# Running sums by a triangular matmul, and small operations moved between engines, in a fused attention, mixture-of-experts and convolution block

**Trace summary.** How to read it: one execution, slowest core, us unless ns; L and a number is a source line. 1 busy time by engine, 2 the same in 40 slices (tenths; PEclk the granted TensorE clock), 3 DMA queues, 4 the chain that set the end, 5 groups by cost and what they waited for, 6 DMA issues and landing times. The chain is left out here.

```text
span 1011.3 us, 15729 instructions
## 1 busy us (share of the span) xinstructions
PE 780.9 (77%) x5256; PEld 618.3 (61%) x5264; DVE 654.9 (65%) x1544; ACT 320.9 (32%) x688; POOL 634.8 (63%) x508
## 2 busy tenths in 40 slices
PE   4767562499999993687887878768681599999993
PEld 3656451499999993332443434334241599999993
DVE  4777776457555542589999999999872245555541
ACT  1322110244444441313423324232221344444440
POOL 5236777168777775214566777677555468777874
PEclk9977555699999997779787977888765699999997
DMA  9993121245444434540422505144103244444434
GB/s 201 222 219 91 58 66 55 69 71 96 88 85 83 84 30 87 114 94 0 105 73 60 117 14 115 37 90 98 40 26 99 64 85 85 85 83 83 85 32 104
DMA packets 106242, 85.87 MB, mean 85 GB/s; under 512 B 12544, under 2 KB 89728, under 8 KB 106112
## 3 DMA queue, kind: packets, MB, share of 16 engines
q1 hardware_dynamic: 79040, 66.02, 27.7%
q0 software_dynamic: 27136, 19.02, 14.0%
HBM read 47.72 MB, written 39.39 MB: 86 GB/s over the span
## 5 line engine op out<-in xcount | busy, mean ns | idle before, releaser
L558 POOL DMA_INDIRECT resid<-yb,send_at x160 | 251.4, 1571 | 91.9 <-DVE yb L1073 48.5
L1393 PE MATMUL bank<-xbT_hi,w_lo 128*128 128x256 f32 x640 | 195.3, 305 | 5.1 <-DVE xbT_lo L1054 4.9
L1395 PE MATMUL bank<-xbT_hi,w_hi 128*128 128x256 f32 x640 | 181.8, 284 | 0.0
L1394 PE MATMUL bank<-xbT_lo,w_hi 128*128 128x256 f32 x640 | 181.7, 284 | 0.0
L1063 DVE TENSOR_TENSOR hid<-silu_g,bank 128x512 f32<-128x512 f32 x160 | 109.9, 687 | 93.4 <-PE bank L1395 66.8
L1195 DVE TENSOR_TENSOR arena_w<-taps,arena 128x2048 f32<-128x2048 f32 x64 | 156.8, 2453 | 10.1 <-PE bank L1535 4.9
L1418 PE MATMUL bank<-w_sb,hid 128*128 128x128 f32 x1280 | 155.6, 275 | 0.0
L729 ACT ACTIVATE silu_g<-bank 128x512 f32<-128x512 f32 x160 | 94.1, 588 | 177.1 <-PE bank L1395 177.0
L1418 PEld LDWEIGHTS bank<-w_sb,hid 128*128 128x128 f32 x1280 | 149.8, 192 | 0.0
L520 POOL DMA_INDIRECT slots<-xf,scatter_at x64 | 102.4, 1600 | 59.5 <-DVE scatter_at L1046 38.2
L1393 PEld LDWEIGHTS bank<-xbT_hi,w_lo 128*128 128x128 f32 x640 | 122.9, 192 | 7.3 <-DVE xbT_lo L1054 5.7
(11 more groups left out here) (172 smaller groups left out, 1237.7 us busy)
## 6 DMA issues: line engine op xcount, KB each, us to landing
taps<-ci_pad SPq DMA_DIRECT2D x56, 257.5 KB, 5.7
slots<-arena_w SPq DMA_DIRECT2D x16, 650.0 KB, 13.0
xb<-slots SPq DMA_DIRECT2D x16, 650.0 KB, 6.7
w_sb<-w12T SPq DMA_DIRECT2D x16, 512.0 KB, 3.9
w_sb<-w3T SPq DMA_DIRECT2D x16, 256.0 KB, 4.3
resid<-X SPq DMA_DIRECT2D x16, 256.0 KB, 2.3
resid<-yb,send_at POOLq DMA_INDIRECT x160, 3.3
taps<-ci_pad SPq DMA_DIRECT2D x8, 257.0 KB, 8.0
```

What stands on the lines that cost most here:

```text
L558: eng.indirect_dma_start(resid[r], bass.IndirectOffsetOnAxis(send_at[b][:, t:t + 1], 0), yb[b][:, t, :], None, compute_op=ALU.add).then_in ...
L1393: eng.matmul(to, ws[1], xs[0], start=True, stop=False)
L1394: eng.matmul(to, ws[0], xs[1], start=False, stop=False)
L1395: return eng.matmul(to, ws[0], xs[0], start=False, stop=True)
```

**Starting point.**

| what | before |
|---|---|
| median of three runs | 1013.99 us |
| profiled execution | 1013.07 us |
| its span | 1011.3 us |
| PE busy, matmul | 780.9 us (77%) |
| VectorE (DVE) busy | 654.9 us (65%) |
| GpSimd (POOL) busy | 634.8 us (63%) |
| ScalarE (ACT) busy | 320.9 us (32%) |

**Computes.**

```python
x = x + attn_a(layernorm(x))
x = x + ffn(layernorm(x))
x = x + attn_b(layernorm(x))
x = x + ffn(layernorm(x))

def attn_b(x):                      # the convolution: 16 heads of 8 channels, 31 taps
    avg = cumsum(x, axis=1) / arange(1, l + 1)[None, :, None]
    ci = by_head(avg)
    dyn, gate = split(ci @ W_pe + b_pe)
    w = softmax(stt + sigmoid(gate) * dyn)
    out = sum(w[..., k] * padded(ci)[:, k:k + l] for k in range(31))
    v = out @ W_fc.T + x
    return (v - mean(v)) / sqrt(var(v) + eps) * gamma + beta

def ffn(x):                         # routing
    top_v, top_i = top_k(x @ router_w.T, 2)
    ev = exp(top_v - max(top_v))
    top_p = ev / (sum(ev) + 1e-12)
    ...
```

**Patch.** Four things are altered. The transposes of z become four matmuls by a triangle of ones widened with ones, so that PSUM holds the sums within a group; one VectorE operation adds the sum carried from the group before and multiplies by the inverse counts, and a second keeps the carry. The negated means are made on GpSimd, between the power and the shift. Epsilon is added to the variance as a second tensor, not as a constant. In the second routing, the denominator of the weights is made on ScalarE after its exponential, and the reciprocal is written straight to its column.

```diff
@@ gpsimd, constants
-            eng.memset(ones_f[:, :], 1.0)
+            eng.memset(up_to[:, :], 1.0).then_inc(s["rooted"], 1)
+            eng.wait_ge(s["rooted"], 1 + SEED)
+            eng.affine_select(out=up_to[:, 0:P], in_=up_to[:, 0:P], compare_op=ALU.is_ge, fill=0.0,
+                              base=0, pattern=[[1, P]], channel_multiplier=-1)
             eng.memset(minus_half[:, :], -0.5)
+            for n, value in (("a", LN_EPS), ("r", LN_EPS * LN_EPS), ("z", LN_EPS), ("v", CONV_EPS)):
+                eng.memset(eps[n][:, :], value)
@@ gpsimd, scale_shift
                 eng.tensor_tensor(rstd[norm][:, :], var_eps[norm][:, :], minus_half[:, :],
                                   ALU.pow).then_inc(s["rooted"], 1)
-                roots[0] += 1
+                eng.tensor_scalar(neg_mean[norm][:, :], mv[norm][:, :, 0], -1.0, None, ALU.mult).then_inc(s["rooted"], 1)
+                roots[0] += 2
                 eng.wait_ge(s["rooted"], roots[0] + SEED)
@@ scalar, gap_exp
-                eng.activation(e_gap[:, :], gap[:, :], ACT.Exp).then_inc(s["gap_exp"], 1)
+                if r == 0:
+                    eng.activation(e_gap[:, :], gap[:, :], ACT.Exp).then_inc(s["gap_exp"], 1)
+                else:
+                    eng.activation(e_gap[:, :], gap[:, :], ACT.Exp).then_inc(s["e_gap_late"], 1)
+                    eng.wait_ge(s["e_gap_late"], i * GPB + q + 1)
+                    eng.activation(den[:, :], e_gap[:, :], ACT.Identity, bias=one[:, 0:1]).then_inc(s["gap_exp"], 1)
@@ vector, moments
-                eng.tensor_scalar(neg_mean[norm][:, :], mv[norm][:, :, 0], -1.0, None, ALU.mult)
-                eng.tensor_scalar(var_eps[norm][:, :], mv[norm][:, :, 1], scale, eps, ALU.mult, ALU.add)\
-                   .then_inc(s[f"var_{norm}"], 1)
+                if norm == "r":
+                    ins = eng.scalar_tensor_tensor(var_eps[norm][:, :], mv[norm][:, :, 1], 1.0 + LN_EPS, eps[norm][:, :],
+                                                   ALU.mult, ALU.add)
+                else:
+                    ins = eng.tensor_tensor(var_eps[norm][:, :], mv[norm][:, :, 1], eps[norm][:, :], ALU.add)
+                ins.then_inc(s[f"var_{norm}"], 1)
@@ vector, weigh
-                chain(eng.tensor_scalar(den[:, :], e_gap[:, :], 1.0, 1e-12, ALU.add, ALU.add))
-                chain(eng.reciprocal(prob[:, :], den[:, :]))
-                eng.tensor_copy(xf[p][:, :, WEIGHT], prob[:, :])
-                eng.tensor_tensor(xf_twin[p][:, :, WEIGHT], e_gap[:, :], prob[:, :], ALU.mult)
+                if r == 0:
+                    chain(eng.tensor_scalar(den[:, :], e_gap[:, :], 1.0, 1e-12, ALU.add, ALU.add))
+                chain(eng.reciprocal(xf[p][:, :, WEIGHT], den[:, :]))
+                eng.tensor_tensor(xf_twin[p][:, :, WEIGHT], e_gap[:, :], xf[p][:, :, WEIGHT], ALU.mult)
@@ vector, means
-                chain(eng.tensor_tensor_scan(cum[p][:, :], ones_f[:, :], bank[7][:, :],
-                                             0.0 if q == 0 else cum[1 - p][:, GN - 1:GN], ALU.mult, ALU.add))
-
+                past = 0.0 if q == 0 else carry[1 - p][:, 0:1]
+                if q + 1 < GPB:
+                    chain(eng.tensor_scalar(carry[p][:, :], bank[7][:, GN - 1:GN], past, None, ALU.add))
                 eng.wait_ge(s["dyn_ready"], tile(i, q, GT - 1) - 2 * GT)
                 eng.wait_ge(ci_stored[p], half(i, q, 0, 1) - 16)
-                eng.tensor_tensor(ci[p][:, :], cum[p][:, :], inv_count[:, GN * q:GN * (q + 1)], ALU.mult)\
-                   .then_inc(s["ci_ready"], 1)
+                eng.scalar_tensor_tensor(ci[p][:, :], bank[7][:, :], past, inv_count[:, GN * q:GN * (q + 1)],
+                                         ALU.add, ALU.mult).then_inc(s["ci_ready"], 1)
@@ tensor, turn_z
-                    mm = eng.transpose(bank[7][:, P * j:P * (j + 1)], z[(i * GPB + q) % 3][:, j, :], ident[:, :])
+                    mm = eng.matmul(bank[7][:, P * j:GN], z[(i * GPB + q) % 3][:, j, :], up_to[:, 0:GN - P * j],
+                                    start=(j == 0), stop=(j == GT - 1))
```

More of the change, by code:

```diff
@@ L81, in hybrid_block @@
         ones = sb("ones", [P, GN], bf16)
-        ones_f = sb("ones_f", [P, GN])
+        up_to = sb("up_to", [P, GN])
         same_head = sb("same_head", [P, H])
@@ L86, in hybrid_block @@
         minus_half = sb("minus_half", [P, GT])
+        one = sb("one", [P, 1])
         iota_e = sb("iota_e", [P, E])
@@ L107, in hybrid_block @@
         X = sb("X", [P, NT, C])
+        eps = {n: sb(f"eps_{n}", [P, GT]) for n in "arzv"}
         stats, mv, var_eps, rstd, neg_mean, shift = (
@@ L188, in hybrid_block @@
         den = sb("den", [P, GT])
-        prob = sb("prob", [P, GT])
         w12_sb = two("w12_sb", [P, 2 * F])
@@ L199, in hybrid_block @@
         z = [sb(f"z{n}", [P, GT, C]) for n in range(3)]
-        cum = two("cum", [P, GN])
+        carry = two("carry", [P, 1])
         ci = two("ci", [P, GN])
@@ L224, in hybrid_block @@
             "var_r", "rstd_r", "xf_ready", "xf_copied", "ids_ready", "xfT_ready", "xfT_copied", "logits_ready",
-            "hits_ready", "gap_ready", "gap_exp", "pos_ready", "routed",
+            "hits_ready", "gap_ready", "gap_exp", "e_gap_late", "pos_ready", "routed",
             "w_high", "w_split", "xbT_ready", "xbT_copied", "xbT_high", "xbT_low", "g_ready", "u_ready", "silu_ready", "hid_ready",
@@ L454, in _ @@
             eng.memset(ident[:, :], 0.0)
+            eng.memset(one[:, :], 1.0 + 1e-12)
             eng.memset(before[:, :], 1.0).then_inc(s["consts_pool"], 1)
@@ L471, in _ @@
             eng.memset(unused[:, :, :], 0.0).then_inc(s["rooted"], 1)
-            eng.wait_ge(s["rooted"], 1 + SEED)
+            eng.wait_ge(s["rooted"], 2 + SEED)
             eng.iota(unused[:, :, ROW:ROW + 1], pattern=[[P, CT], [0, 1]], base=NT * P, channel_multiplier=1,
@@ L501, in scale_shift @@
                                   ALU.mult).then_inc(s[f"rstd_{norm}"], 1)
-            roots = [1]
+            roots = [2]
             def shift_x(i, q):
@@ L902, in conv_consts, with moments @@
                     eng.wait_ge(s["consts"], 1)
-            def moments(chain, norm, tile_at, scale, eps):
+            def moments(chain, norm, tile_at):
                 for j in range(GT):
@@ L924, in key_moments @@
                     eng.wait_ge(s["x_in"], 16 * (i + 1))
-                moments(chain, "a", lambda j: tile_of(X, i, q, j), 1.0, LN_EPS)
+                moments(chain, "a", lambda j: tile_of(X, i, q, j))
             def key_rows(i, q):
@@ L987, in route_moments @@
             def route_moments(chain, i, q, r):
-                moments(chain, "r", lambda j: tile_of(X, i, q, j), 1.0 + LN_EPS, LN_EPS * LN_EPS)
+                moments(chain, "r", lambda j: tile_of(X, i, q, j))
             def route_rows(i, q):
@@ L1211, in v_moments @@
                 eng.wait_ge(s["v_out"], grp(i, q))
-                moments(chain, "v", lambda j: bank[6][:, C * j:C * (j + 1)], 1.0, CONV_EPS)
+                moments(chain, "v", lambda j: bank[6][:, C * j:C * (j + 1)])
             def v_rows(chain, i, q):
@@ L1266, in _ @@
                     eng.wait_ge(x_back[g + 2], 16)
-                    moments(chain, "z", at_x(g + 2), 1.0, LN_EPS)
+                    moments(chain, "z", at_x(g + 2))
                 if now:
```

**Predicted.** VectorE was taken to bound the convolution. 9 us from the shorter sum plus 6 from the negated mean of z and the denominator, minus 3 given back, made 12 us less: 1002 us, likely between 991 and 1010.

**Effect.** Run time went up by 1.7%.

The changed kernel takes 1034.08 us, the median of four runs from 1023.95 to 1039.33, against 1013.84 us for the kernel before (1013.09 to 1014.88). The ratio is 1.0166, with a 95% interval from 1.0093 to 1.0238: slower, by an amount known only roughly.

The account below looks back on a forecast made before the run.

Parts of the forecast that it names:

- the wider matmuls: On TensorE in the convolution: the triangle's matmuls add about 0.7 us a group, which its slack covers.
- VectorE's shorter sum: On VectorE in the convolution: without the scan, 1.1 us less for each of eight groups, 9 us in all.
- the negated means on GpSimd: Within each norm's chain: about 0.3 us a group given back; with about 1 us of constants, 3 us in all.
- VectorE bounds the convolution: VectorE, busy 47.25 of 50 us, sets the convolution's time, so work taken from it should come off.
- waits would move: VectorE waits about 1 us at the denominator; operations behind the weights may then wait for GpSimd's bias.
- the negated mean of z and the denominator: On VectorE, with a small copy: 2.3 us a group go, 0.8 us of it kept as gain, 6 us in all.
- The other side: TensorE and GpSimd's longer chain limit each of eight steps, costing 2 us each: about 1018 us; chance of slower 0.08.

Follow-up runs that it names:

- the triangle alone: The kernel before with only the triangle of ones, the carry and the new sum-and-scale; negated means, epsilons and denominators as before: 1031.79 us, ratio 1.0192.

**Why the prediction was wrong.**

The prediction said 1002 us, between 991 and 1010, with 0.08 for slower. The kernel took 1034.08 us by the median; by the ratio it was 1.66% slower than before (0.93 to 2.38%).

**The main cause is TensorE's time for the triangle of ones.** The prediction put the wider matmuls at about 0.7 us a group and "inside its slack", because TensorE was busy 41.3 of 50 us where VectorE was busy 47.3. That is the step that failed, in its size and in its conclusion. The four transposes of a group took 0.63 us at the higher level of the clock (2.4 GHz) and 1.08 at the lower (1.2 GHz); the four matmuls took 2.40 and 4.61, so the change adds 1.8 or 3.5 us a group. Streaming more columns on TensorE in the kernel before, and changing nothing else, made it 2.27% slower (1.83 to 2.71%). Cutting the matmuls to 128 columns in the changed kernel, which leaves the sums across the four tiles of a group out of its output, brought the loss from 1.66% to 0.47% (0.15 to 0.78%). A lower mean clock is not what makes this loss: in runs with a granted clock of 0.828 the kernel before took 1019.18 and 1024.19 us and the one with more columns 1040.51.

The loss from it falls in two places. At the start of the convolution, at the lower clock, VectorE has little else to do while the sums of the first two groups are made. These are its waits for them, in the kernel before and in the changed one (total us, times, longest):

```profile
DVE cum L1162 <- PE bank L1487: 4.9, 2, 4.5
```

```profile
DVE carry L1180 <- PE bank L1503: 11.5, 2, 8.3
```

VectorE's first division of a group's sums, from which the steps are counted, came 4 to 6 us later than before in all four kernels with the wide matmuls (the whole change, the triangle alone, the whole change with the negated means put back on VectorE, and the kernel before with more columns on TensorE). In the steps that follow, one group's turn each, TensorE had used its slack to absorb stretches at a lower clock. A step of the kernel before at a granted clock of 0.77 took 43.9 us, with TensorE busy 36.9; a step of the changed kernel at 0.76 took 48.8, with TensorE busy 40.4. From 430 to 790 us VectorE's tap products waited 23.5 us for TensorE's additions where they had waited 4.9. At 0.88 and more a step still took 43 to 44 us. With VectorE's shorter sum and matmuls of 128 columns in the kernel before, a step at 0.76 took 42.3 us, with TensorE busy 37.1. So the slack that the busy shares showed covered the wide matmuls in the steps at the high clock only. Not all of a long step is the columns', though: in the changed kernel with matmuls of 128 columns, two steps at 0.71 and 0.74 took 47.3 and 45.4 us. How much of it the other parts make there is not shown. Nor do the runs settle why the clock fell in one step and not in another of the same instructions: after pauses of 2.92 and 3.02 us on TensorE, the two gate matmul records that followed took 2.04 us in one step and 1.10 in the other.

That the transposes were cheap and the matmuls were not was there to be read: a transpose shows as one record, an fp32 matmul as two, and the fp32 gate matmuls of 512 columns showed at 731 ns a record in the mean over both levels. By columns alone (1280 against 512, 2.5 times) the estimate from the transposes is 1.6 us for the four; two records of 731 ns for each 512 columns give an estimate of 3.7, between the measured 2.40 and 4.61. A matmul by the triangle of only 128 columns took 1.13 us for four where the transposes took 0.63. The Trainium skill, "TensorE: Matmul & The Clock Gate", section "Terms", calls the transpose mode of trn2 four times faster for FP32. The trace agrees in kind only: between these four matmuls and the four transposes there are 1.8 times, and the measured figure decides.

**The second cause is the negated means on GpSimd.** The prediction gave them about 0.3 us a group. One such operation took 0.22 to 0.27 us where no tap product of VectorE ran, but 1.41 to 2.15 beside one, and each group has three. With the transposes and the scan put back, and only the other three parts of the change left, the kernel was still 0.80% slower (0.50 to 1.09%). The last step of the convolution shows how. These are GpSimd's three operations for the routing's norm in the changed kernel, and VectorE's three tap products beside them:

```profile
760.10 6.69 DVE L1211 TENSOR_TENSOR arena_w<-taps,arena 128x2048 f32<-128x2048 f32 x3
760.26 3.02 POOL L503 TENSOR_TENSOR rstd_r<-var_eps_r,minus_half 128x4 f32<-128x4 f32 x1 [4.59 <-DVE var_eps_r L926]
...
763.27 1.41 POOL L505 TENSOR_SCALAR neg_mean_r<-mv_r 128x4 f32<-128x4 f32 x1
...
764.76 2.09 POOL L508 TENSOR_TENSOR shift_r<-neg_mean_r,rstd_r 128x4 f32<-128x4 f32 x1
```

The same place in the kernel before:

```profile
737.96 6.69 DVE L1195 TENSOR_TENSOR arena_w<-taps,arena 128x2048 f32<-128x2048 f32 x3
738.13 2.98 POOL L496 TENSOR_TENSOR rstd_r<-var_eps_r,minus_half 128x4 f32<-128x4 f32 x1 [4.67 <-DVE var_eps_r L913]
...
741.19 1.32 POOL L500 TENSOR_TENSOR shift_r<-neg_mean_r,rstd_r 128x4 f32<-128x4 f32 x1
```

One product lasts 6.69 / 3 = 2.23 us, so the three end at 762.33, 764.56 and 766.79. GpSimd's negation ends at 764.68 and its shift at 766.85, each just behind the end of a product. One more operation on four elements therefore cost one more product, 2.2 us: from the start of the power to the end of the shift it was 6.6 us (760.26 to 766.85) against 4.4 before. The last step was 3.1 to 3.5 us longer in the three kernels run with the means on GpSimd, and not longer in the four others, so this part of the loss is theirs. The rest of the 0.80% is not divided among the negated means, the epsilons and the denominators: the means were never moved alone.

**That VectorE bounds the convolution was only half true.** It lost 15.4 us of busy time there (306.2 to 290.7), and the kernel was no faster. The shorter sum was also run in the kernel before with matmuls of 128 columns, which take 1.13 us a group on TensorE where the transposes took 0.63. That was worth 0.25% (0.51% less to 0.02% more), some 2.5 us where 9 were forecast, and the interval takes in nothing at all. VectorE was busy 10.0 us less there, and most of it went into waits: for ScalarE's normalized rows 13.6 us instead of 11.4, for TensorE's additions 10.8 instead of 4.9. The rows wait for GpSimd, which first issues four scatters (from 563.07 to 570.19 in one step of the changed kernel), then takes the power. That VectorE's shorter sum cannot shorten this chain is argued from these rows, not tested.

**That waits would move was right.** The prediction counted only 0.8 us of the 2.3 for the negated mean of z and the denominator as gained, partly since the operations behind the weights might wait for GpSimd in their place. They did: the weights' product rose from 159 to 686 ns. So did one that it had not named, the variance plus epsilon, from 158 to 1012. Each was seen to end with an operation of GpSimd (652.57 against 652.55 us, 644.42 against 644.39). The Trainium skill, "SBUF — State Buffer", section "Who interferes with whom", says that a VectorE operation with two inputs in SBUF contends with a GpSimd operation that reads SBUF, and that the one issued first holds the other off for its whole length. The trace agrees for the product, which began at 651.55 us, after GpSimd's addition at 650.31, and ended with it. The variance took 1.53 us for four elements and ended with GpSimd's subtraction too, but its record begins first (642.89 against 643.31), so who was first is not seen there.

**The other side was named, and given too small a chance and too small a price.** The prediction's way to a slower kernel was TensorE and the longer chain through GpSimd setting each step, 2 us in each of eight, 1018 us in all. Both had a part in it, and the loss was 20 us by the medians, 17 by the ratio.

**What to carry to other kernels.**

Slack read from busy shares may hold only for the clock at which it was read: ask whether the engine still fits into a step at the lower level before moving work to it. When a short operation of one engine lasts as long as a neighbour's operation beside it, taking it away moves the wait to the next operation, and one more short operation on the neighbour can cost a whole long one. Price a matmul from a row of the same kind and type, not from a transpose of the same size.

**What the runs showed of the hardware.**

- Four fp32 matmuls of 128 x 128 by 128 columns took 1.13 us where four fp32 transposes took 0.63, both at the higher level of the clock.
- GpSimd's negated mean of 128 x 4 elements took 0.22 to 0.27 us where no tap product of VectorE ran, and 1.41 to 2.15 beside one, from 460 to 790 us of the changed kernel.
- The time of one kernel goes with the clock that TensorE is granted over the run, and which of the two leads is not shown: the kernel before took from 1009.94 us at 0.843 to 1024.19 us at 0.828, the one with more columns on TensorE from 1025.40 us at 0.848 to 1040.51 us at 0.828.
